# Routed experts after gated attention: ScalarE's copy of the turned tile placed behind the ReLU, and all row statistics behind the weighted sum

## Chip, cores and metric

The kernel runs on one core of a Trainium2 chip. The metric is the time of one execution on the device in microseconds, lower is better. The core has five engines that run their own instruction streams and wait for each other through semaphores: TensorE (PE in the profile; its weight loads are PEld), VectorE (DVE), ScalarE (ACT), GpSimd (POOL) and SyncE (SP), which here only issues DMAs.

## What is computed

Four batches of 1024 rows of 256 numbers go through a gated cross attention over 77 context rows each, and then through a mixture of eight experts, of which each row takes the two with the largest gates:

```python
# x: (4, 1024, 256); context: (4, 77, 192); w1: (8, 256, 1024); w2: (8, 1024, 256)
x1 = layernorm(_layernorm(x), ln1_g, ln1_b);  x2 = layernorm(ctx, ln2_g, ln2_b)
q = x1 @ Wq + bq;  k = x2 @ Wk + bk;  v = x2 @ Wv + bv
attn = softmax(q @ k.T * E ** -0.5)
x = x + tanh(g_xattn) * ((attn @ v) @ Wo + bo)
n = _layernorm(x)
gates = softmax(n @ gate_w + gate_b);  values, chosen = top_k(gates, 2)
hidden = relu(n @ w1[e] + b1[e]);  expert_out[e] = hidden @ w2[e] + b2[e]
x = x + tanh(g_ffn) * sum(values * expert_out[chosen])
```

## The kernel before

A batch has T = 8 tiles of 128 rows. Batches 0 and 1 go through attention first, while the expert weights are loaded and split into a high and a low half of 16 bits. Then the expert loop runs over S = 71 slots; a slot s is 128 rows that were scattered to one expert. Batches 2 and 3 have their attention inside this loop: batch 2 is at step j = s - 1, batch 3 at step j = s - 17, for j from 0 to 14. In step j tile j - 2 is turned and scored, and tile j - 3 attended, so that slots 3 to 11 and 19 to 27 carry attention tiles. The slots around them have the row statistics, the choice of experts and the scatter of rows to HBM.

There is no scheduler. Each engine's order is what its block writes out, and an engine works through it strictly in order. In a slot s:

- TensorE: `turn_rows(s + 2)` turns the rows of a later slot (L1869); `hidden(s + 1)` is the first product (L1886 to L1890); `attention_mid` turns the probabilities of tile j - 3 (L1739) and the rows of tile j - 2 (L1717); `output(s)` is the second product (L1908 to L1910, with two loads of address registers between them); `attention_end` does `scores` of tile j - 2 (L1732) and `attend` of tile j - 3 (L1750). Scores waits for the turned tile in SBUF (`s_xT`) and for the probabilities of the tile before (`s_prT`).
- ScalarE: `softmax_exp` (L813); `rows_T(s + 2)` (L930); eight `h_bias(s + 1)` (L940); `rows_copy` (L808), which copies the turned tile from PSUM to `xT` for scores; two `h_hi(s + 1)` (L949), the ReLU's high half, each after a half of h_sum; `y_scale(s)` (L956), after the last output matmul.
- VectorE: `residual` of the tile attended in the slot before (L1293, after a reciprocal, L1285); `score_in` (L1269) and the negated maximum (L1275); `gate(s + 2)` (L1533, L1534); two `h_sum(s + 1)` (L1541), each after four h_bias; `prob_copy` (L1281); two `h_low(s + 1)` (L1549); `y_sum(s)` (L1556), after y_scale. The row statistics `stats_1` (L1052) of a new batch stand in steps j = 0 and 1, two tiles ahead of y_sum and two behind it; `mean_1` takes all eight.
- GpSimd: `scatter(s)` adds the rows of y_sum to the output in HBM (L703), and one scatter waits for the one before to land; between them it scatters the rows of a batch (L626) and takes roots of variances (L648).

Of the kernel before, what the change touches and what calls it, by code (L numbers as in the profile page):

```python
# [5 lines left out]
def gated_attention_and_routed_experts(  # L6
# [20 lines left out]
    T = L // P  # L27
# [6 lines left out]
    S = (KO * N + E * (P - 1)) // P  # L34
# [24 lines left out]
    with ExitStack() as ctx:  # L59
# [379 lines left out]
        def tile_at(j):  # L439
            return [j] if 0 <= j < T else []  # L440

        def attention_steps(s):
            return [(b, s - AT[b]) for b in range(NB, B) if 0 <= s - AT[b] <= 14]
# [292 lines left out]
        def _(act):  # L736
# [66 lines left out]
            def rows_copy(b, i):  # L803

                act.wait_ge(s_t1, b * T + i + 1)
                if b * T + i >= 2:
                    act.wait_ge(s_sc, b * T + i - 1)
                a.copy(xT[i % 2][:], turned(b, i).rearrange("p (c t) -> p c t", c=ND)).then_inc(s_xT, 1)  # L808
# [15 lines left out]
            def high_rows(b, first, last):  # L824
                act.wait_ge(s_xn, b * T + last)
                if b:
                    act.wait_ge(s_scat, b * KO * T * 16)
                else:
                    act.wait_ge(s_zst, 16)
                a.copy(xe16[:, first:last, 0:D], xb[b % 2][:, first:last, 0:D]).then_inc(s_x16h, last - first)  # L830
# [14 lines left out]
            def gate_exp(b):  # L845
                act.wait_ge(s_lgd, b + 1)
                a.activation(ex[:], lgd[:], ACT.Exp).then_inc(s_ex, 1)
# [61 lines left out]
            def attention_start(s):  # L909
                for b, j in attention_steps(s):  # L910
                    for i in tile_at(j - 3):
                        softmax_exp(b, i)

            def attention_rows(s):
                for b, j in attention_steps(s):
                    for i in tile_at(j - 2):
                        rows_copy(b, i)

            def attention_mid(s):
                for b, j in attention_steps(s):  # L920
                    if j == 12:
                        gate_exp(b)
                    if j in (13, 14):
                        high_rows(b, 4 * (j - 13), 4 * (j - 12))

            def rows_T(s):
                act.wait_ge(g_T, s + 1)
                if s >= 2:
                    act.wait_ge(g_mm1, NHB * (s - 1))
                a.copy(xTh[s % 2], turned_x).then_inc(g_xT, 1)  # L930

            def h_bias(s):
                act.wait_ge(s_tab, 3 * (round_of(s) + 1))
                e = act.value_load(exp_tab[0:1, s:s + 1], min_val=0, max_val=E - 1)
                for c in range(NH):
                    if c % 2 == 0:
                        act.wait_ge(g_mm1, NHB * s + c // 2 + 1)
                    if s and c % (NH // 2) == 0:
                        act.wait_ge(g_hl, 2 * s - 1 + 2 * c // NH)
                    a.activation(hb[:, c * P:(c + 1) * P], bank[c // 2][:, (2 * (c % 2) + 1) * P:2 * (c % 2 + 1) * P],  # L940
                                 ACT.Identity, bias=b1s[:, ds(e * NH + c, 1)]).then_inc(g_tb, 1)

            def h_hi(s):
                for j in range(2):
                    act.wait_ge(g_hb, 2 * s + j + 1)
                    if s >= 2:
                        act.wait_ge(g_mm2, s - 1)
                    half = slice(j * H // 2, (j + 1) * H // 2)
                    a.activation(hh[s % 2][:, half], hb[:, half], ACT.Relu).then_inc(g_hh, 1)  # L949

            def y_scale(s):
                act.wait_ge(g_mm2, s + 1)
                act.wait_ge(g_q, s + 1)
                if s >= 2:
                    act.wait_ge(g_y2, s - 1)
                a.activation(y1[s % 2], summed, ACT.Copy, scale=q[s % U][:, 0:1]).then_inc(g_y1, 1)  # L956
# [9 lines left out]
            for s in range(S):  # L966
                attention_start(s)
                if s + 2 < S:
                    rows_T(s + 2)
                if s + 1 < S:  # L970
                    h_bias(s + 1)
                attention_rows(s)
                if s + 1 < S:
                    h_hi(s + 1)
                attention_mid(s)
                y_scale(s)
# [3 lines left out]
        def _(dve):  # L980
# [67 lines left out]
            def stats_1(b, first, last):  # L1048
                if first == 0:
                    dve.wait_ge(s_x[b % 2], x_landed[b])  # L1050
                for i in range(first, last):
                    v.bn_stats(st[b % 2][:, i, :], xb[b % 2][:, i, 0:D]).then_inc(s_st, 1)  # L1052
# [224 lines left out]
            def prob_copy(b, i):  # L1277
                dve.wait_ge(s_p2, b * T + i + 1)
                if i >= 2:
                    dve.wait_ge(s_o, b * T + i - 1)  # L1280
                v.tensor_copy(prT[i % 2][0:LC, :], prob_T(b, i)).then_inc(s_prT, 1)  # L1281
# [54 lines left out]
            def choose_index(b):  # L1336
                v.memset(tick[:], 0)
                for i in range(T):
                    v.max_index(ix[:, i, :], mx[:, i, :], lg[:, i, :]).then_inc(s_ix, 1)
# [14 lines left out]
            def gates(b):  # L1354
                dve.wait_ge(s_ex, b + 1)
                v.tensor_reduce(gs[:], ex[:], AX.X, ALU.add).then_inc(s_gs, 1)
                v.tensor_tensor(ge[:], ex[:], msk[:], ALU.mult).then_inc(s_ge, 1)
                dve.wait_ge(s_gs, b + 1)
                v.reciprocal(gr[:], gs[:]).then_inc(s_gr, 1)
                dve.wait_ge(s_gr, b + 1)  # L1360
                v.tensor_scalar(gr[:], gr[:], tg[:, 1:2], None, ALU.mult).then_inc(s_gtg, 1)
                dve.wait_ge(s_gtg, b + 1)
                dve.wait_ge(s_ge, b + 1)
                if b:
                    dve.wait_ge(s_scat, b * KO * T * 16)
                else:
                    dve.wait_ge(s_zst, 16)
                v.tensor_tensor(xext[:, :, GC:TC], ge[:], gr[:].rearrange("p (t a) -> p t a", a=1).to_broadcast([P, T, E]),
                                ALU.mult).then_inc(s_gx, 1)
# [96 lines left out]
            def attention_mid(s):  # L1466
                for b, j in attention_steps(s):
                    for i in tile_at(j - 3):
                        prob_copy(b, i)

            def attention_late(s):
                for b, j in attention_steps(s):
                    if j in (0, 1):
                        stats_1(b, 4 * j, 4 * j + 2)
                    if j == 12:
                        choose_index(b)
                    if j == 13:
                        gates(b)
                    if j == 14:
                        low_rows(b, 0, T // 2)  # L1480
                for r in range(2, B):
                    if s == CNT[r] + 2:
                        counts_1(r)

            def attention_end(s):
                if s == CNT[1] + 2:
                    tables(1)
                for b, j in attention_steps(s):
                    if j in (0, 1):
                        stats_1(b, 4 * j + 2, 4 * j + 4)  # L1490
                    if j == 1:
                        mean_1(b)
                    if j == 11:
                        choose_1(b)
                    if j == 12:
                        choose_2(b)
                    if j == 13:
                        places(b)
                    if j == 14:
                        low_rows(b, T // 2, T)  # L1500
                if s == CNT[1]:
                    counts_1(1)
                if s == CNT[1] + 1:
                    counts_2()
                for r in range(2, B):
                    if s == CNT[r] + 2:
                        counts_2()
                    if s == CNT[r] + 3:
                        tables(r)
                if s == CNT[3] + 4:  # L1510
                    partials_1()
                if s == CNT[3] + 5:
                    partials_2()
                if s == CNT[3] + 6:
                    tables(B)
                if s in ROWS:
                    addresses(*ROWS[s])
                if s == CNT[3] + 7:
                    pads()
                if s == CNT[3] + 8:  # L1520
                    pads_place()
# [442 lines left out]
```

## Time and profile before

| | us |
|---|---|
| median of 3 runs | 574.46 (574.19 to 577.2) |
| profiled execution | 577.2, span 575.4 |
| TensorE busy | 511.1 (89%) |
| ScalarE busy | 423.0 (74%) |
| VectorE busy | 409.5 (71%) |
| GpSimd busy | 255.8 (44%) |

The profiled execution is the slowest of the three. TensorE's busy share is an average: it is at 100% in the stretches of 50 us from 400 to 550 us, and at 94 to 99% in those from 150 to 400 us, where attention and experts share the engines. TensorE's clock is granted in full (1.00) from 150 to 550 us.

### The profile page before, as it was taken

What the parts mean: (1) busy time and instruction counts of PE and PEld (TensorE: products, weight loads), DVE (VectorE), ACT (ScalarE), POOL (GpSimd) and SP (SyncE); (2) the same over time, 40 slices, a digit from 0 to 9 for tenths busy, and PEclk for the clock granted to TensorE, in tenths of its full rate; (3) what the DMA queues carried; (4) which work ended last, traced back from release to release, by engine and by line L of the source; (5) the groups of instructions that cost most, each with busy time, mean ns of one, the idle gap of its engine ahead of it and who ended that gap; (6) DMA issues with size and microseconds to landing.
All of it is one profiled execution on the core that took longest, in us unless ns stands there. A gap on an engine that the chain in (4) does not pass through costs nothing.

```text
span 575.4 us, 15500 instructions
## 1 busy us (share of the span) xinstructions
PE 511.1 (89%) x4767; PEld 430.0 (75%) x4767; DVE 409.5 (71%) x1217; ACT 423.0 (74%) x1093; POOL 255.8 (44%) x221
## 2 busy tenths in 40 slices
PE   8957837576999999998999999899999999999991
PEld 4535415335878888887888898789999999999981
DVE  3259797898887768897776898787666666566660
ACT  1659699677756778775677787678888888888870
POOL 3101237742772224867622387763767322323222
PEclk9985575568999999999999999999999999999996
DMA  6999503234633334243433323444333323233121
GB/s 165 368 383 368 203 18 116 81 114 132 155 88 76 76 64 76 38 98 86 102 63 62 65 52 73 101 102 67 75 59 60 49 47 59 39 57 57 22 29 18
DMA packets 47968, 57.06 MB, mean 99 GB/s; under 512 B 7191, under 2 KB 43533, under 8 KB 47759
## 3 DMA queue, kind: packets, MB, share of 16 engines
q1 hardware_dynamic: 32559, 36.60, 21.5%
q0 software_dynamic: 14064, 18.55, 17.7%
q10 hardware_dynamic: 1264, 0.93, 0.5%
q8 instruction: 39, 0.64, 0.5%
q14 instruction: 42, 0.34, 0.2%
HBM read 33.19 MB, written 24.49 MB: 100 GB/s over the span
## 4 chain that ended last, share of the span: by engine, by line
PE 43%; DVE 5%; issue 3%; DMA 2%; POOL 2%; ACT 1%; DVEq 1%; ACTq 0%; POOLq 0%
PE hid L1886 7%; PE bank L1908 7%; PE hid L1890 7%; PE bank L1910 7%; PE bank L1909 7%; PE hid L1889 3%; PE hid L1887 3%; DMA out_dram<-pool,idx 2%; PE bank L1869 2%; DVE pool L1541 1%; POOL out_dram L703 1%; PE bank L1750 1%; PE bank L1732 1%; POOL xs L626 1%; DVE pool L1556 1%
## 5 line engine op out<-in xcount | busy, mean ns | idle before, releaser
L703 POOL DMA_INDIRECT out_dram<-pool,idx x71 | 111.8, 1575 | 193.8 <-DVE idx L1533 87.8
L940 ACT ACTIVATE pool<-hid,b1s 128x128 f32<-128x128 f32 x568 | 167.6, 375 | 10.0 <-PE hid L1890 2.8
L1886 PE MATMUL hid<-pool,w1h 128*128 128x256 f16 x568 | 155.5, 274 | 7.7 <-DVE pool L1541 5.3
L1908 PE MATMUL bank<-w2h,pool 128*128 x568 | 154.8, 273 | 2.7 <-issue 2.1
L1890 PE MATMUL hid<-pool,w1h 128*128 128x256 f16 x568 | 155.4, 274 | 0.0
L1910 PE MATMUL bank<-w2h,pool 128*128 x568 | 154.8, 273 | 0.0
L1909 PE MATMUL bank<-w2l,pool 128*128 x568 | 154.8, 273 | 0.0
L1541 DVE TENSOR_TENSOR pool<-hid,pool 128x512 f32<-128x512 f32 x142 | 95.7, 687 | 61.2 <-ACT pool L940 61.1
L1887 PE MATMUL hid<-pool,w1l 128*128 128x128 f16 x568 | 124.8, 220 | 0.0
L1889 PE MATMUL hid<-pool,w1l 128*128 128x128 f16 x568 | 124.8, 220 | 0.0
L949 ACT ACTIVATE pool<-pool 128x512 f16<-128x512 f32 x142 | 89.3, 638 | 41.2 <-DVE pool L1541 41.2
L1549 DVE SCALAR_TENSOR_TENSOR pool<-pool 128x512 f16<-128x512 f32 x142 | 95.0, 692 | 5.4
L626 POOL DMA_INDIRECT xs<-xext,dest x64 | 71.8, 1122 | 36.6 <-DVE xext L1319 18.5
L1908 PEld LDWEIGHTS bank<-w2h,pool 128*128 128x128 f16 x568 | 55.5, 98 | 10.9 <-issue 4.2
L1886 PEld LDWEIGHTS hid<-pool,w1h 128*128 x568 | 55.7, 98 | 10.5 <-issue 8.7
L1889 PEld LDWEIGHTS hid<-pool,w1l 128*128 x568 | 55.8, 98 | 6.8
L1910 PEld LDWEIGHTS bank<-w2h,pool 128*128 128x128 f16 x568 | 55.6, 98 | 6.4
L1909 PEld LDWEIGHTS bank<-w2l,pool 128*128 128x128 f16 x568 | 55.6, 98 | 6.3
L1887 PEld LDWEIGHTS hid<-pool,w1l 128*128 x568 | 55.7, 98 | 5.7
L1890 PEld LDWEIGHTS hid<-pool,w1h 128*128 x568 | 55.8, 98 | 0.0
L956 ACT ACTIVATE pool<-bank,q 128x256 f32<-128x256 f32 x71 | 33.2, 467 | 18.3 <-PE bank L1910 18.2
L1556 DVE SCALAR_TENSOR_TENSOR pool<-pool,q 128x256 f32<-128x256 f32 x71 | 34.3, 483 | 16.3 <-ACT pool L956 12.4
(276 smaller groups left out, 733.8 us busy)
## 6 DMA issues: line engine op xcount, KB each, us to landing
pool<-xs SPq DMA_DIRECT2D x71, 132.5 KB
pool<-in_L_ffn_w_dram SPq DMA_DIRECT2D x8, 1024.0 KB, 8.5
xb<-in_x_dram SPq DMA_DIRECT2D x3, 1024.0 KB, 11.3
w1h<-in_L_ffn_w_dram SPq DMA_DIRECT2D x2, 1024.0 KB, 10.9
w1l<-in_L_ffn_w_dram SPq DMA_DIRECT2D x2, 1024.0 KB, 11.6
w2h<-in_L_ffn_w_dram SPq DMA_DIRECT2D x2, 1024.0 KB, 13.7
w2l<-in_L_ffn_w_dram SPq DMA_DIRECT2D x2, 1024.0 KB, 12.6
out_dram<-xb SPq DMA_DIRECT2D x2, 1024.0 KB, 4.8
```

The lines of the kernel that those rows point to most:

```text
L703: g.indirect_dma_start(out=out_rows, out_offset=bass.IndirectOffsetOnAxis(ap=idx[s % U][:, 0:1], axis=0), in_=y2[s % 3], in_offset=None, c ...
L940: a.activation(hb[:, c * P:(c + 1) * P], bank[c // 2][:, (2 * (c % 2) + 1) * P:2 * (c % 2 + 1) * P], ACT.Identity, bias=b1s[:, ds(e * NH + ...
L949: a.activation(hh[s % 2][:, half], hb[:, half], ACT.Relu).then_inc(g_hh, 1)
L1541: v.tensor_tensor(part, main, part, ALU.add).then_inc(g_hb, 1)
L1549: v.scalar_tensor_tensor(hl[s % 2][:, half], hb[:, half], 0.0, hh[s % 2][:, half], ALU.max, ALU.subtract).then_inc(g_hl, 1)
L1886: t.matmul(o, wh, xhl, start=True, stop=False)
L1887: t.matmul(o[:, 0:P], wl, xh, start=False, stop=False)
L1889: t.matmul(o[:, 0:P], wl, xh, start=False, stop=False)
L1890: mm = t.matmul(o, wh, xhl, start=False, stop=True)
L1908: t.matmul(o, hh[s % 2][:, hs], wh, start=c == 0, stop=False)
L1909: t.matmul(o, hh[s % 2][:, hs], wl, start=False, stop=False)
L1910: mm = t.matmul(o, hl[s % 2][:, hs], wh, start=False, stop=c == NH - 1)
```

## The change

ScalarE's `rows_copy` moves from between `h_bias` and `h_hi` to behind `h_hi`, ahead of `y_scale`: the helper `attention_rows` is dissolved into `attention_mid`. VectorE's `stats_1` in steps j = 0 and 1 is no longer split around `y_sum`: all four tiles of a step stand behind it. Nothing else moves; the orders of TensorE, GpSimd and SyncE are the same.

```diff
-            def attention_rows(s):
+            def attention_mid(s):
                 for b, j in attention_steps(s):
                     for i in tile_at(j - 2):
                         rows_copy(b, i)
-
-            def attention_mid(s):
-                for b, j in attention_steps(s):
                     if j == 12:
                         gate_exp(b)
...
                 if s + 1 < S:
                     h_bias(s + 1)
-                attention_rows(s)
-                if s + 1 < S:
                     h_hi(s + 1)
                 attention_mid(s)
                 y_scale(s)
...
             def attention_late(s):
                 for b, j in attention_steps(s):
-                    if j in (0, 1):
-                        stats_1(b, 4 * j, 4 * j + 2)
                     if j == 12:
                         choose_index(b)
...
                 for b, j in attention_steps(s):
                     if j in (0, 1):
-                        stats_1(b, 4 * j + 2, 4 * j + 4)
+                        stats_1(b, j * T // 2, (j + 1) * T // 2)
                     if j == 1:
                         mean_1(b)
```

ScalarE in slot 3 before, from its last h_bias on (the same rows come back in the slots 4 to 10 and 19 to 26; `pool` holds the hidden values, `xT` the turned tile):

```order
L940 ACTIVATE pool<-hid,b1s 128x128
L808 COPY xT<-bank 128x256
L949 ACTIVATE pool<-pool 128x512 x2
L956 ACTIVATE pool<-bank,q 128x256
L813 ACTIVATE pr,psum_p<-pr,nms 128x77
```

And in the changed kernel, whose lines stand three lower from here on:

```order
L937 ACTIVATE pool<-hid,b1s 128x128
L946 ACTIVATE pool<-pool 128x512 x2
L808 COPY xT<-bank 128x256
L953 ACTIVATE pool<-bank,q 128x256
L813 ACTIVATE pr,psum_p<-pr,nms 128x77
```

The copy has changed places with the pair of h_hi.

VectorE in slot 2 before, from h_low to the mean (`st` are the statistics, the row with `q` is y_sum, `row_tab` to `prT` the tables of slots):

```order
L1549 SCALAR_TENSOR_TENSOR pool<-pool 128x512 x2
L1052 BN_STATS st<-xb 128x6 x2
L1556 ISA
L1556 SCALAR_TENSOR_TENSOR pool<-pool,q 128x256
L1178 CAST row_tab<-bank 1x16
L1180 TENSOR_SCALAR exp_tab<-row_tab 1x16
L1183 TENSOR_SCALAR exp_tab<-exp_tab 1x16
L1185 TENSOR_SCALAR prT<-exp_tab 1x16
L1052 BN_STATS st<-xb 128x6 x2
L1056 MEMSET tick 128x1
L1058 BN_AGGR mv<-st 128x2 x8
```

And in the changed kernel:

```order
L1542 SCALAR_TENSOR_TENSOR pool<-pool 128x512 x2
L1549 ISA
L1549 SCALAR_TENSOR_TENSOR pool<-pool,q 128x256
L1173 CAST row_tab<-bank 1x16
L1175 TENSOR_SCALAR exp_tab<-row_tab 1x16
L1178 TENSOR_SCALAR exp_tab<-exp_tab 1x16
L1180 TENSOR_SCALAR prT<-exp_tab 1x16
L1047 BN_STATS st<-xb 128x6 x4
L1051 MEMSET tick 128x1
L1053 BN_AGGR mv<-st 128x2 x8
```

Y_sum and the tables come ahead of all four statistics.

TensorE, which waits for the copy, has the same order before and after. Where output ends and the next slot's work begins it stands so (before, slot 7):

```order
L1910 MATMUL bank<-w2h,pool 128x256
L1732 MATMUL bank<-KQ,xT 128x85 x2
L1750 MATMUL bank<-VO,prT 128x264
L1869 MATMUL bank<-ident,pool 128x128 x4
L1886 MATMUL hid<-pool,w1h 128x256
```

## Rows read from the trace of the kernel before

**Rows 1.** Waits of ScalarE and VectorE, 170 to 320 us: total, times, longest.

```profile
ACT pr L813 <- DVE nms L1275: 30.6, 15, 2.7
...
DVE pool L1541 <- ACT pool L940: 22.9, 28, 1.6
```

**Rows 2.** Timeline of ScalarE in slot 7: start, length, engine, line, work.

```profile
190.32 0.42 ACT L808 COPY xT<-bank 128x256 f32<-128x256 f32 x1
190.57 1.29 ACT L949 ACTIVATE pool<-pool 128x512 f16<-128x512 f32 x2
191.77 0.46 ACT L956 ACTIVATE pool<-bank,q 128x256 f32<-128x256 f32 x1
```

**Rows 3.** Timeline of VectorE, slot 7 and the start of slot 8.

```profile
190.51 0.69 DVE L1541 TENSOR_TENSOR pool<-hid,pool 128x512 f32<-128x512 f32 x1 [0.34 <-ACT pool L940]
191.12 0.28 DVE L1281 COPY prT<-bank 77x128 f32<-77x128 f32 x1
...
192.51 0.48 DVE L1556 SCALAR_TENSOR_TENSOR pool<-pool,q 128x256 f32<-128x256 f32 x1
...
193.10 0.49 DVE L1293 SCALAR_TENSOR_TENSOR xb<-bank,rsum,xb 128x264 f32<-128x264 f32 x1
...
197.35 0.69 DVE L1541 TENSOR_TENSOR pool<-hid,pool 128x512 f32<-128x512 f32 x1 [0.34 <-ACT pool L940]
197.96 0.28 DVE L1281 COPY prT<-bank 77x128 f32<-77x128 f32 x1
```

**Rows 4.** Timeline of TensorE at the ends of slots 7 and 8.

```profile
191.42 0.27 PE L1910 MATMUL bank<-w2h,pool 128*128 x1
191.54 0.65 PE L1732 MATMUL bank<-KQ,xT 128*128 128x85 f32 x4
192.02 0.65 PE L1750 MATMUL bank<-VO,prT 77*128 77x264 f32 x2
...
198.21 0.27 PE L1910 MATMUL bank<-w2h,pool 128*128 x1
198.38 0.65 PE L1732 MATMUL bank<-KQ,xT 128*128 128x85 f32 x4
```

**Rows 5.** Timeline of batch 0's attention, where TensorE and VectorE wait.

```profile
46.23 0.36 ACT L808 COPY xT<-hid 128x256 f32<-128x256 f32 x1
46.64 1.15 PE L1732 MATMUL hid<-KQ,xT 128*128 128x85 f32 x4 [1.29 <-ACT xT L808]
...
58.52 1.15 PE L1732 MATMUL hid<-KQ,xT 128*128 128x85 f32 x4
...
59.70 0.30 DVE L1269 SCALAR_TENSOR_TENSOR pr<-hid,rs,cst 128x77 f32<-128x77 f32 x1 [0.75 <-PE hid L1732]
```

**Rows 6.** Timeline of slot 4: output, scores, y_sum, residual.

```profile
168.27 0.27 PE L1908 MATMUL bank<-w2h,pool 128*128 x1 [0.40 <-issue]
...
170.23 0.64 PE L1732 MATMUL bank<-KQ,xT 128*128 128x85 f32 x4
...
171.20 0.47 DVE L1556 SCALAR_TENSOR_TENSOR pool<-pool,q 128x256 f32<-128x256 f32 x1
172.56 0.49 DVE L1293 SCALAR_TENSOR_TENSOR xb<-bank,rsum,xb 128x264 f32<-128x264 f32 x1
```

**Rows 7.** Timeline of slot 3, the first with a copy.

```profile
162.72 0.57 PE L1732 MATMUL bank<-KQ,xT 128*128 128x85 f32 x4
...
164.31 0.46 ACT L956 ACTIVATE pool<-bank,q 128x256 f32<-128x256 f32 x1
165.50 0.29 DVE L1269 SCALAR_TENSOR_TENSOR pr<-bank,rs,cst 128x77 f32<-128x77 f32 x1
...
166.99 2.18 ACT L940 ACTIVATE pool<-hid,b1s 128x128 f32<-128x128 f32 x8
```

**Rows 8.** Timeline of slot 2: y_sum and the scatter that waits for it.

```profile
158.65 0.47 DVE L1556 SCALAR_TENSOR_TENSOR pool<-pool,q 128x256 f32<-128x256 f32 x1
159.88 1.60 POOL L703 DMA_INDIRECT out_dram<-pool,idx  x1 [0.98 <-DVE pool L1556]
```

## The prediction

> **What bounds the kernel now.** The change touches only the slots of the expert loop in which the attention of batches 2 and 3 also runs, so I read the stretch of 170 to 320 us first. The list of waits [rows 1] shows two engines that wait for each other: ScalarE waits 15 times for VectorE's negated maximum (30.6 us in total), VectorE 28 times for ScalarE's bias (22.9 us). Two large waits that point at each other are the sign of a loop. The timelines of one slot, s = 7, show it closed. VectorE starts its second h_sum at 190.51 and the next slot's at 197.35 [rows 3]: a period of 6.84 us. From the first of these on it works without a gap, through prob_copy, the two h_low, y_sum, reciprocal, residual, score_in and the maximum; then ScalarE goes exp, rows_T, eight h_bias, and the last h_bias releases h_sum again. TensorE is a near second: from one scores to the next it takes the same 6.84 us, but 0.17 us lie between the last output matmul and the scores at 198.38, where there are 0.12 at 191.54 [rows 4]. So it has 0.05 us to spare and its own work is 6.79 us. Why it waits there is in the rows as well: scores needs prob_copy, which ends at 197.96 + 0.28 = 198.24 [rows 3], 0.14 before the matmul.
>
> So the loop of VectorE and ScalarE sets the pace with TensorE 0.05 us behind, and what the moved copy does depends on who waits for it. The copy (rows_copy) now runs 190.32 to 190.74 [rows 2]; its reader, scores, starts at 191.54 [rows 4]. It is 0.8 us early.
>
> **Part one: rows_copy behind h_hi, 16 times** (slots 3 to 10 and 19 to 26). What is removed ahead of h_hi is worth nothing. ScalarE's step from copy to h_hi is 0.25 us (190.32 to 190.57), so the first h_hi could start that much sooner. But the second h_hi waits for the second h_sum, which ends at 190.51 + 0.69 = 191.20 in any case, and VectorE, who reads the first h_hi in h_low, is busy with h_sum and prob_copy until about 191.3 [rows 2, 3]. Both ends of the gain are 0.
>
> What is added behind h_hi: the copy now waits in ScalarE's queue for the second h_hi, and so for the second h_sum. It takes the place y_scale had, 191.77 [rows 2], and ends at 192.19. From a copy's end to TensorE's first matmul are 0.05 us (46.23 + 0.36 = 46.59, matmul 46.64 [rows 5]), so scores starts at 192.24, 0.70 us later than now. Attend is queued behind it: 0.48 us on and 0.65 long [rows 4], it starts at 192.72 and ends at 193.37. VectorE's next step, residual, waits for attend; from the end of a matmul to VectorE are 0.03 us (58.52 + 1.15 = 59.67, VectorE at 59.70 [rows 5]). So residual can start at 193.40, and it starts at 193.10 now [rows 3]. The slack was 0.40 us, the delay is 0.70, and **0.30 us** of it land on VectorE, inside the loop, in each such slot. The delay doesn't wash out: the next copy hangs on the next h_sum, which hangs on this residual. The new period is 7.14 us, TensorE (6.79) waits about 0.35 at each scores.
>
> Y_scale is queued behind the copy too. It starts 0.25 after it, at 192.02, or when the output matmuls are done. With TensorE waiting 0.35 ahead of scores, the last of them starts at 192.24 - 0.35 - 0.12 = 191.77 and ends at 192.04, so y_scale runs about 192.08 to 192.54 and y_sum starts 0.07 late, at 192.58. From y_sum to residual are 0.59 (192.51 to 193.10), which makes 193.17, before the 193.40 of attend. This cost is covered, by attend's; it is not a second term.
>
> Which of the 16 pay? Tile 0 (slots 3 and 19) has no attend. In slot 3 scores runs at 162.72 now; after the change it waits for the copy at y_scale's old place, 164.31 [rows 7], which with 0.44 + 0.05 gives 164.80. Its 0.57 us end in time for score_in at 165.50. TensorE's next hidden is late by 2.1 us, but the last pair of h_bias (from 166.99, six steps of 0.26: 168.5) waits for it, and it is done at about 168.3: 164.80 and, by the timeline, 0.4 for scores, 0.2 for turn_rows, 2.6 for hidden and 0.2 for the last matmul's tail. So slot 3 itself costs nothing. In slot 4 the address table stands between y_sum and residual (171.20 to 172.56 [rows 6]), and attend, moved 0.7 us, still ends before 172.56: no cost that way. But TensorE brings slot 3's delay along: 164.80 plus its own 6.79 less one attend, 0.48, puts the next scores at 171.11 instead of 170.23. Then the output matmuls end at about 171.26, y_scale runs 171.30 to 171.76 and y_sum starts at 171.80 instead of 171.20: **0.6 us** once. Its ends are 0 (if TensorE catches up) and 1.0: today TensorE shows a gap of 0.40 us at "issue" in this slot's output [rows 6], behind a wait that goes; if the gap stays, it comes on top. In slots 19 and 20 the same sum ends within 0.1 us of today; I count 0. What is left are slots 5 to 10 and 21 to 26, twelve of one pattern: 12 x 0.30 = **3.6 us**. Ends for one slot: 0.13 (below) and 0.45 (the two latenesses of attend and y_sum add up in part), that is 1.6 to 5.4 us.
>
> A page bears on the 0.42 us. The rows show a copy every 0.25 us of queue but 0.42 long. The Trainium skill, Perfetto Trace Analysis, section Optimizing Scalar/DVE Operations, says that an operation's latency in the profile is about twice the busy time of its access overhead, since the write acknowledgement overlaps with the next instruction. If scores could start when the queue moves on and not when the copy ends, attend's delay would be 0.53 instead of 0.70 and the whole would come to about 2.2 us instead of 4.2; by the row at 46.64, TensorE waits for the end.
>
> **Part two: two bn_stats moved behind y_sum, in four slots** (1, 2, 17, 18). The same eight statistics stand in the same slots; y_sum moves ahead of two of them, whose pair takes 0.66 us of queue. In slot 2, y_sum starts at 158.65 and the scatter that waits for it at 159.88, 0.76 after y_sum's end [rows 8]; it would go at about 159.2. GpSimd's next work there, the root of the variances, waits for the last statistic, and VectorE reaches that at the same time as before. Nobody on VectorE or ScalarE waits for a scatter of the same slot. So: 0, with 4 x 0.66 = 2.6 us of gain as the far end, if the scatters were the chain, and 0.1 of loss. The row tables come 0.66 us sooner in slot 2, for row loads that are needed slots later: 0.
>
> **Sum.** 3.6 + 0.6 + 0 = 4.2 us. The profiled execution took 577.2 us (span 575.4) and would take 581.4; it is the slowest of the three shown. Against their median of 574.46 us the forecast is **578.7 us**. Nothing behind slot 26 gives it back: those slots hang on the same VectorE, and past 366 us TensorE is back to back.
>
> **The rivals.**
> *TensorE's register loads come out of cover.* Each slot loads matmul addresses into registers; after a wait ahead of output, rows 6 show a gap of 0.40 us. If the new wait at scores uncovered as much in each of the 14 slots, TensorE would need 6.79 + 0.40 plus a rest of the wait: about 0.6 us per slot, 8 us, **582.5 us**. Against it: the new wait stands a whole hidden ahead of output, so the loads have time to get ahead again. Chance 0.11.
> *The result is there when the queue moves on:* copies follow each other in 0.25 us and not 0.42, so attend is late by 0.70 - 0.17 = 0.53, of which 0.40 are slack: 12 x 0.13 + 0.6 = 2.2 us, **576.7 us**. The row at 46.64 speaks against it. Chance 0.10.
> *The copy is hidden, not slower.* It decides at 0.40 us: up to that delay of attend, VectorE never waits. If attend's true end were 0.3 us before the modelled one, the cost of all slots would be gone, **574.5 us**. For it: ends of matmuls are modelled. Against it: the 0.03 us in rows 5 fit these ends. Chance 0.06.
> *The scatters bind after all* and the copy is hidden: 574.5 - 2.6 = **571.9 us**, faster. Chance 0.03.
>
> **How the numbers follow.** The forecast has the other 0.70, with a range of its own of 577.3 to 580.8 us. The range given is 575.5 to 582.5: it takes in the forecast, the sooner result and the register loads, and leaves out about 0.1. One half per cent, 2.9 us, is about what a measurement of this kernel can tell from no change. The cases give: slower by more than that 0.79 (the forecast but for its lowest end, and the register loads), within it 0.18, faster 0.03.
>
> **What would show it.** In the slots 5 to 10 of the changed kernel: the copy right behind the second h_hi; scores 0.05 us behind the copy's end, with TensorE idle ahead of it some 0.35 us; attend's end 0.03 before residual, with VectorE idle 0.3 us ahead of residual, where it had none; a period of 7.14 instead of 6.84 us. In slots 11 to 16 and from 366 us on, the pace of before. The forecast is wrong if VectorE has no such idle time (then the copy is hidden), if TensorE has gaps at "issue" in each output (then the registers), or if the slots 1, 2, 17 and 18 get shorter by more than 0.1 us each.

## The result, and the profile after

The changed kernel takes 585.05 us (median of 4 runs, 581.98 to 585.85) beside 575.42 us of the kernel before on the same chip: a ratio of 1.0166, with an interval of 1.0132 to 1.0201. The forecast was slower, 578.7 us, in a range of 575.5 to 582.5. The direction was right, the size was half of what came, and the time lies outside the range. The profiled execution took 585.26 us, its span is 583.5 where it was 575.4: 8.1 us to explain. (The medians lie 9.6 us apart. The profiled execution of the kernel before is the slowest of its four, so the last 1.5 us have no trace that could place them.)

The page of the changed kernel begins (span, then busy time, its share and the number of instructions):

```profile
span 583.5 us, 15500 instructions
...
PE 515.2 (88%) x4767; PEld 433.1 (74%) x4767; DVE 411.4 (71%) x1217; ACT 423.5 (73%) x1093; POOL 256.3 (44%) x221
```

The same instructions; TensorE is busy 4.1 us longer with them, more than VectorE (1.9) or ScalarE (0.5). A pure wait would not add busy time: something made TensorE's work slower.

The lists of waits of TensorE (140 to 340 us) and VectorE (170 to 340 us) of the changed kernel, in the columns of [rows 1]:

```profile
PE bank L1725 <- ACT xT L808: 8.6, 15, 2.6
...
DVE xb L1288 <- PE bank L1743: 2.7, 12, 0.2
...
DVE pool L1549 <- ACT pool L953: 0.8, 1, 0.8
```

All three are new. TensorE waits 15 times for the copy ahead of scores, and VectorE twelve times for attend ahead of residual: twelve is the number of slots that the prediction named. The third is y_sum of slot 4, which waits once for y_scale.

Slot 6 of the changed kernel, which answers to [rows 2], [rows 3] and [rows 4]. Timeline of ScalarE, VectorE and TensorE, lines picked:

```profile
188.39 0.63 ACT L946 ACTIVATE pool<-pool 128x512 f16<-128x512 f32 x1 [0.24 <-DVE pool L1534]
188.93 0.35 ACT L808 COPY xT<-bank 128x256 f32<-128x256 f32 x1
189.18 0.48 ACT L953 ACTIVATE pool<-bank,q 128x256 f32<-128x256 f32 x1
...
187.66 0.69 DVE L1534 TENSOR_TENSOR pool<-hid,pool 128x512 f32<-128x512 f32 x1 [0.34 <-ACT pool L937]
189.82 0.49 DVE L1549 SCALAR_TENSOR_TENSOR pool<-pool,q 128x256 f32<-128x256 f32 x1
190.61 0.49 DVE L1288 SCALAR_TENSOR_TENSOR xb<-bank,rsum,xb 128x264 f32<-128x264 f32 x1 [0.23 <-PE bank L1743]
194.87 0.69 DVE L1534 TENSOR_TENSOR pool<-hid,pool 128x512 f32<-128x512 f32 x1 [0.34 <-ACT pool L937]
...
189.33 0.68 PE L1725 MATMUL bank<-KQ,xT 128*128 128x85 f32 x4 [0.20 <-ACT xT L808]
189.84 0.65 PE L1743 MATMUL bank<-VO,prT 77*128 77x264 f32 x2
```

The chain can be read off: h_sum ends at 188.35, the second h_hi runs from 188.39, the copy ends at 189.28, scores starts at 189.33, attend ends at 190.49, residual starts at 190.61. Residual stood 2.59 us behind the second h_sum before and stands 2.95 behind it now; h_sum follows h_sum after 7.21 us instead of 6.84.

Slots 3 and 4, the counterpart of [rows 7] and [rows 6], timeline of ScalarE and TensorE, lines picked:

```profile
164.32 0.35 ACT L808 COPY xT<-bank 128x256 f32<-128x256 f32 x1
...
164.72 1.15 PE L1725 MATMUL bank<-KQ,xT 128*128 128x85 f32 x4 [2.63 <-ACT xT L808]
165.67 0.63 PE L1862 MATMUL bank<-ident,pool 128*128 128x128 f16 x4
166.10 0.42 PE L1879 MATMUL hid<-pool,w1h 128*128 128x256 f16 x1
...
171.11 0.27 PE L1732 MATMUL bank<-ident,pr 128*77 128x128 f32 x1
...
169.00 0.62 ACT L937 ACTIVATE pool<-hid,b1s 128x128 f32<-128x128 f32 x2 [0.65 <-PE hid L1883]
174.26 0.47 ACT L953 ACTIVATE pool<-bank,q 128x256 f32<-128x256 f32 x1 [0.58 <-PE bank L1903]
```

After the wait of 2.63 us the scores take 1.15 us instead of 0.57, and a hidden matmul 0.42 instead of 0.27. Hidden runs from 166.10 to 171.11, 5.0 us, where the prediction had 2.6. ScalarE, which had no such wait in this slot before, waits for each pair of it. The windows say what it is. Of the changed kernel, 160 to 165, 165 to 168, 168 to 171 and 171 to 175 us: the length, the busy time (instructions) of PE, PEld, DVE, ACT and POOL, then the granted clock, the DMA share and GB/s:

```profile
160.00:165.00 5.00, 2.37 (x21) 1.91 (x19) 4.67 (x19) 1.91 (x5) 3.76 (x3) 0.92 0.24 28
165.00:168.00 3.00, 3.00 (x20) 2.62 (x21) 1.57 (x7) 1.25 (x6) 2.19 (x3) 0.50 0.25 92
168.00:171.00 3.00, 3.00 (x21) 2.38 (x19) 0.69 (x1) 1.59 (x6) 2.30 (x2) 0.50 0.25 89
171.00:175.00 4.00, 4.00 (x37) 3.57 (x36) 2.18 (x5) 2.51 (x6) 0.00 (x0) 1.00 0.28 33
```

And of the kernel before, two of the same stretches:

```profile
165.00:168.00 3.00, 2.37 (x24) 1.74 (x21) 1.41 (x7) 1.84 (x8) 2.18 (x3) 1.00 0.25 90
168.00:171.00 3.00, 2.73 (x24) 2.46 (x25) 2.50 (x5) 2.92 (x9) 2.55 (x2) 1.00 0.25 90
```

TensorE's clock was at 0.50, which is 1.2 GHz, while it worked off hidden(5), and at 1.00, 2.4 GHz, throughout this stretch before. It fell while TensorE was idle: in finer windows of the same trace it is below 1.00 from 164.2 us on, 0.5 us before scores, and back at 1.00 from 171.0.

### The profile page after: what moved, and what is told of

The parts are those of the page before. It is cut to its first block, busy times and chain, and to the rows that moved or that the text cites. A ratio compares the mean times of both kernels' runs of the same rounds, so it can differ in the third digit from the quotient of the medians.

```text
span 583.5 us, 15500 instructions
## 1 busy us (share of the span) xinstructions
PE 515.2 (88%) x4767; PEld 433.1 (74%) x4767; DVE 411.4 (71%) x1217; ACT 423.5 (73%) x1093; POOL 256.3 (44%) x221
## 4 chain that ended last, share of the span: by engine, by line
PE 53%; DVE 19%; ACT 10%; issue 10%; DMA 3%; POOL 2%; DVEq 1%; ACTq 1%; SPq 0%; POOLq 0%
PE hid L1879 8%; PE hid L1883 8%; PE bank L1903 6%; PE bank L1901 6%; PE bank L1902 6%; PE hid L1880 4%; PE hid L1882 4%; DVE pool L1534 4%; ACT pool L937 3%; PE hid L1581 2%; PE bank L1862 2%; PE bank L1725 2%; DVE w1l L1032 2%; DMA out_dram<-pool,idx 2%; PE bank L1743 1%
```

## Where the 8.1 us lie, slot by slot

One row stands for a slot in every trace: the start of y_sum. The time from one to the next is the slot's period. Worked out from these rows of five traces, in us (executions 2 and 3 are two more of the changed kernel, and the last column is the changed kernel with its long waits filled; both below):

| slots | before | changed | changed, execution 2 | execution 3 | waits filled |
|---|---|---|---|---|---|
| 1 to 3 | 19.10 | 19.40 | 19.32 | 19.40 | 19.34 |
| 4 | 6.09 | **9.69** | **8.32** | 6.67 | 6.67 |
| 5 to 10 | 41.84 | 43.67 | 43.72 | 43.68 | 43.74 |
| 11 | 6.86 | 7.05 | 7.07 | 7.05 | 7.04 |
| 12 to 16 | 31.88 | 31.89 | 31.88 | 31.89 | 31.93 |
| 17 to 19 | 17.72 | 17.85 | 17.86 | 17.86 | 17.86 |
| 20 | 6.80 | 6.80 | **8.32** | **8.33** | 6.67 |
| 21 to 26 | 42.03 | 43.96 | 44.06 | 44.03 | 44.10 |
| 27 | 6.83 | 7.03 | 7.05 | 7.05 | 7.04 |

Two kinds of cost show. The steady one (5 to 10 and 21 to 26) comes to 3.8 to 4.0 us and is there in every execution. The other sits in slots 4 and 20 and comes and goes: 3.0 us in slot 4, or 1.65, or nothing over the 6.67 us that lateness alone gives; in slot 20 8.32 us, or 6.67 to 6.80. The price goes with how long the clock stayed low: from 164.2 to 171.0 us in the profiled execution, which paid 3.0, and from 164.5 to 167.9 in execution 2, which paid 1.65. The rows of the changed column add up to 8.2 us more than before; slot 0 comes 0.2 us sooner and the slots from 28 on take 0.1 us more, which gives the 8.1.

## The experiments

Theory: a loop term of 0.35 us in twelve slots, a lateness of 0.6 us in slot 4, and a clock term behind the waits of slots 3 and 19. The rivals were that the statistics carry the rest, that all copies share the cost evenly, and that a long wait costs by its length alone. Measured times are medians; each ratio is against the kernel before on the same chip, with its interval.

**The copy alone.**

```diff
-                attention_rows(s)
                 if s + 1 < S:
                     h_hi(s + 1)
+                attention_rows(s)
                 attention_mid(s)
```

> The kernel before with rows_copy behind h_hi in all 16 slots; the statistics stay split around y_sum. Clock theory: the wait of TensorE at scores in slot 3, which was 2.63 us long in the changed kernel, lets its clock fall to the lower level for hidden(5), and this alone makes about 3.6 us; the steady slots give 0.35 each. If the clock falls here too, the kernel is about 8 us slower than before, as the changed kernel is (583 to 585). Rival, the statistics matter: y_sum 0.66 us sooner in slots 1 and 2 lets TensorE come to the wait sooner and makes it longer; without that the wait is about 2.1 us, the clock holds in slot 3, and the kernel is only 4.5 us slower than before (about 580).

Measured: 584.98 us beside 576.14, 1.0167 (1.0136 to 1.0197). The whole loss is the copy's. The wait in slot 3 was indeed shorter, 1.81 us (so the moved statistics lengthen it to the 2.63 of the changed kernel), and the rival was half right in that; but the clock fell behind it nevertheless, 0.9 us after scores had begun, and behind the one of 1.93 us in slot 19 too. Windows of this kernel, 165 to 168, 168 to 171 and 275 to 280 us:

```profile
165.00:168.00 3.00, 3.00 (x25) 2.53 (x25) 1.55 (x7) 1.54 (x6) 2.13 (x3) 0.60 0.25 90
168.00:171.00 3.00, 3.00 (x29) 2.65 (x28) 0.94 (x2) 2.15 (x7) 2.36 (x2) 0.83 0.25 90
...
275.00:280.00 5.00, 5.00 (x43) 4.33 (x42) 1.80 (x7) 3.16 (x11) 4.09 (x4) 0.67 0.23 83
```

**The statistics alone.**

```diff
-                    if j in (0, 1):
-                        stats_1(b, 4 * j, 4 * j + 2)
...
-                        stats_1(b, 4 * j + 2, 4 * j + 4)
+                        stats_1(b, j * T // 2, (j + 1) * T // 2)
```

> The kernel before with all four statistics of a step behind y_sum; rows_copy stays ahead of h_hi. The prediction's term for this is 0: y_sum runs up to 0.8 us sooner in slots 1, 2, 17 and 18 and nothing behind them moves, so 575 us, within 1 us of before. Rival, this part carries the missing 4 us: 579.

Measured: 576.05 us beside 576.14, 1.0001 (0.9986 to 1.0016). The term is 0. Y_sum does come 0.7 us sooner in slots 1, 2, 17 and 18, and slots 3 and 19 give it all back.

**All copies late but that of slot 3.**

```diff
+            def first_copy(s):
+                if s == 3:
+                    rows_copy(2, 0)
...
                     for i in tile_at(j - 2):
-                        rows_copy(b, i)
+                        if s != 3:
+                            rows_copy(b, i)
...
                     h_bias(s + 1)
+                    first_copy(s)
                     h_hi(s + 1)
```

> The changed kernel, but in slot 3 alone rows_copy stands ahead of h_hi again. Clock theory: TensorE has no long wait in slot 3, the granted clock stays 1.00, and 3.6 to 3.9 us of the 8.1 go away: 4.2 to 4.5 us slower than before, about 579.5. Rival, the 16 copies share the cost evenly: one copy less gives 0.5 us back, about 584.

Measured: 580.89 us beside 576.14, 1.0123 (1.0085 to 1.0162), and six runs that lie in two groups: four from 579.17 to 581.06, two at 585.65 and 585.86. One copy out of 16 took back 4 us of the median (584.98 with all of them late, on the same chip). With six runs each the intervals of the two ratios overlap, so the trace has to decide against the even share, and it does: slot 4 takes 6.26 us where it took 9.69, and slots 5 to 10 keep their 43.67. In the profiled execution the clock stayed at 1.00 in slots 4 and 20. That the two long runs are those with a fall in slot 20 is an inference: a timed run leaves no trace, and 5 us is more than the 1.65 seen there.

**The copy of slot 3 late, and no other.**

```diff
-                attention_rows(s)
+                if s != 3:
+                    attention_rows(s)
                 if s + 1 < S:
                     h_hi(s + 1)
+                if s == 3:
+                    attention_rows(s)
```

> The kernel before, with rows_copy behind h_hi in slot 3 alone. Clock theory: if the wait lowers the clock here, this one moved copy costs 3 to 4 us, about 579; the twelve slots 5 to 10 and 21 to 26 keep their period of 6.84 us. Rival, plain lateness: TensorE is late by the wait and the clock stays 1.00, so the cost is 0.6 us, about 576.

Measured: 576.4 us beside 576.14, 1.0018 (0.9995 to 1.0041). Neither side is refuted by the median: nine of the twelve runs lie at 577.1 or below, three at 578.4 to 579.8. Runs as long as these three stand among those of the kernel before too (579.63 is its longest), so the times don't say whether the clock fell in them. The profiled execution is one without a fall. TensorE waited and the clock held (waits, and a window):

```profile
PE bank L1735 <- ACT xT L808: 1.8, 1, 1.8
...
165.00:168.00 3.00, 3.00 (x40) 2.83 (x38) 1.25 (x7) 2.06 (x8) 2.39 (x3) 1.00 0.37 134
```

In it slot 4 takes 6.68 us, 0.59 more than before: the lateness term, alone and at full clock, as the prediction had it (0.6).

**The waits filled.** In slots 3 and 19 TensorE multiplies constants while it waits, ten times and eight times.

```diff
                 for b, j in attention_steps(s):
+                    if j == 2:
+                        if b == NB:
+                            pe.wait_ge(s_x1, b * T)
+                        else:
+                            pe.wait_ge(s_prT, b * T)
+                        for _ in range(10 if b == NB else 8):
+                            t.matmul(bank[6][:], ones16[:], ones16[:].rearrange("p (a n) -> p a n", a=1).to_broadcast([P, 4, P]),
+                                     start=True, stop=True)
                     for i in tile_at(j - 2):
                         scores(b, i)
```

> The changed kernel, with matmuls on constants into the free bank of scores in slots 3 and 19, ten and eight of 0.22 us, while TensorE waits for the copy of tile 0. They change no time that anything waits for; TensorE only isn't idle there. Clock theory: the granted clock stays 1.00 from slot 3 to slot 30 in every execution, what is left is 12 x 0.35 + 0.6 for slot 4, 4.8 us over before, 581 us, and the spread between executions shrinks. Rival, TensorE's wait costs by its length and not by the clock: no change from the changed kernel, 585.

Measured: 580.98 us beside 575.05, 1.009 (1.006 to 1.012); the eight runs lie within 2.2 us, 579.87 to 582.03. The filler, the rest of the wait, and the windows:

```profile
162.66 2.32 PE L1823 MATMUL bank<-ones 128*128 128x512 f16 x10
165.44 0.68 PE L1725 MATMUL bank<-KQ,xT 128*128 128x85 f32 x4 [0.46 <-ACT xT L808]
...
165.00:168.00 3.00, 2.56 (x31) 2.43 (x32) 2.22 (x8) 1.76 (x7) 2.39 (x3) 1.00 0.25 90
168.00:171.00 3.00, 3.00 (x32) 2.76 (x31) 1.65 (x4) 2.76 (x10) 2.39 (x3) 1.00 0.25 90
```

Scores starts 0.50 us before y_sum of slot 3 here as in the changed kernel, so what waits for it waits as long, and 18 matmuls whose results nobody reads make the kernel 4 us faster. This decides between length and clock: the wait cost by what it did to the clock. Of the 4 us the slots of the three executions above account for 1.65 to 3.3; the rest is not placed.

**The copy between the halves of h_hi** (kernel before).

```diff
-            def h_hi(s):
-                for j in range(2):
+            def h_hi(s, halves=(0, 1)):
+                for j in halves:
...
+                if s + 1 < S:
+                    h_hi(s + 1, (0,))
                 attention_rows(s)
                 if s + 1 < S:
-                    h_hi(s + 1)
+                    h_hi(s + 1, (1,))
```

> The kernel before, with rows_copy between the two halves of h_hi. By my account the first half costs the copy 0.6 us and the second half 0.7 more, since only the second waits for the second h_sum. Then the copy ends at about 0.8 us before its place in the changed kernel, attend is late by less than its slack of 0.40 us, and the steady slots keep 6.84 us: 576, the same as before; in slots 3 and 19, where both halves of h_hi are late, the wait of TensorE is some 0.6 us shorter than in the changed kernel. Rival, each step of h_hi ahead of the copy costs the same: half of the steady part, 2.1 us, 578.

Measured: 576.18 us beside 575.05, 1.0007 (0.9986 to 1.0028), the same as before. In slot 7 of its trace (ScalarE, then TensorE):

```profile
189.60 0.68 ACT L949 ACTIVATE pool<-pool 128x512 f16<-128x512 f32 x1
190.12 0.42 ACT L808 COPY xT<-bank 128x256 f32<-128x256 f32 x1
190.52 0.63 ACT L949 ACTIVATE pool<-pool 128x512 f16<-128x512 f32 x1
...
190.82 0.65 PE L1734 MATMUL bank<-KQ,xT 128*128 128x85 f32 x4
```

The copy ends 0.28 us ahead of scores, and TensorE's waits for it in slots 3 and 19 are 1.22 and 1.25 us. Of the pair that the change moved the copy behind, only the second half costs: in these slots the first runs right behind the last h_bias, and only the second is held up by VectorE's h_sum (0.24 us of idle time ahead of it at 188.39 in the changed kernel).

**rows_T ahead of softmax_exp,** in the changed kernel and in the one before.

```diff
-                attention_start(s)
                 if s + 2 < S:
                     rows_T(s + 2)
+                attention_start(s)
```

> The changed kernel, with ScalarE's rows_T(s + 2) ahead of softmax_exp. ScalarE waits some 2 us there for VectorE's maximum, so this takes 0.5 us of work out of the loop of the two engines. Loop theory: the loop gets 0.5 us of room, the 0.35 us per slot vanish in it, and the twelve slots run at TensorE's own 6.8 us instead of 7.19: 4.2 us off, 581 if the clock falls once as in most executions. Rival, TensorE bound by its late scores: nothing changes, 585.

Measured: 580.52 us beside 575.05, 1.0081 (1.0055 to 1.0107). Slots 7 to 10 take 6.94 to 6.97 us instead of 7.16 to 7.21, and slots 5 to 11 and 21 to 27 together 2.7 us less than in the changed kernel, of the 4.1 that they had lost. So TensorE's late scores alone were not the bound. The rest is a wait that I had called covered; waits of VectorE in this kernel:

```profile
DVE pool L1549 <- ACT pool L953: 3.8, 11, 0.8
...
DVE xb L1288 <- PE bank L1743: 0.7, 3, 0.2
```

With room in the loop, residual no longer waits for attend, and y_sum waits 0.3 us for y_scale instead, since TensorE ends output late: y_scale starts 0.04 us behind the last output matmul.

> The kernel before with rows_T(s + 2) ahead of softmax_exp. TensorE's own work, 6.79 us, is the bound right behind the loop's 6.84, so the steady slots gain 0.05 us each, and slots 4 and 20, where TensorE waits for the exponential, gain or lose a few tenths: 575 to 576, within 1 us of before. Rival, the slots are bound by the loop alone: 12 x 0.5 = 6 us faster, 570.

Measured: 573.36 us beside 575.05, 0.9963 (0.9941 to 0.9985): faster than both kernels, and by more than I expected. The slots 6 to 10 take 6.65 to 6.71 us with no wait of TensorE between output and scores, so its own work is 6.70 and not 6.79 us; most of the difference is scores, which takes 0.57 us here and 0.65 in [rows 4]. TensorE then sets the pace, and the 6 us of the rival aren't reached. ScalarE's waits in it, 170 to 320 us, against [rows 1]:

```profile
ACT pr L813 <- DVE nms L1275: 11.0, 15, 1.4
ACT pool L930 <- PE bank L1869: 9.3, 15, 0.7
```

**Both remedies in the changed kernel.** The diffs of the filled waits and of rows_T together.

> The changed kernel with both remedies: constants' matmuls in TensorE's waits of slots 3 and 19, and rows_T ahead of softmax_exp. If the clock and the loop are two separate terms, both go: the clock's 3 to 4 us and most of the loop's 4.2 us, of which 0.1 us per slot was left when rows_T alone was moved. What stays is slot 4's 0.6 us and about 1.2: 577, 2 us over before. If they are one effect seen twice, the second remedy brings nothing over the first, 581.

Measured: 578.48 us beside 575.82, 1.0053 (1.0032 to 1.0075). Of the changed kernel's 1.66% two thirds are gone, more than either remedy takes alone (to 0.90% and 0.81%), so they aren't one effect seen twice. But it is short of the sum of the two, and 1.5 us over what I expected: rows_T alone took 4.5 us off the median, and only 2.7 of them lie in the loop's slots. Why the rest went there is open; fewer falls of the clock would fit.

**The changed kernel again, in two more executions.** No edit.

> The changed kernel once more, for the clock in slots 3 to 4 and 19 to 20 in another execution. Clock theory: TensorE waits about 2 us or more in slot 3 and 1.9 in slot 19; the granted clock falls to 0.5 behind the first in most executions, behind the second in some, and an execution without a fall takes 581, with one 584 to 585, with two 588.

> The changed kernel a third time, with the same expectation: by the clock theory its time goes with the number of falls, 581, 584 to 585 or 588. By a rival in which the extra time has another cause, the time is about 585 whatever the clock does.

Measured: 584.7 and 584.83 us. TensorE waited 2.60 and 1.85 us in execution 2 and 2.68 and 1.86 in execution 3. The clock fell at both waits in execution 2 and at the second alone in execution 3, whose slot 4 took 6.67 us. Windows of execution 3:

```profile
168.00:171.00 3.00, 3.00 (x35) 2.78 (x33) 1.17 (x4) 3.00 (x12) 2.39 (x3) 1.00 0.34 123
...
275.00:280.00 5.00, 5.00 (x40) 4.18 (x38) 1.66 (x4) 3.81 (x12) 3.88 (x4) 0.68 0.23 83
```

The slots follow the clock, as the table shows. The totals don't follow the number of falls as I expected: two falls took 584.7 us and not 588, and by the totals alone the rival's 585 fits both. Execution 3 with one fall isn't 1.65 us faster than execution 2 with two, as its y_sum of slot 0 was already 1.8 us later, before any slot that the change touches.

## Why the prediction was wrong

*The bound* was read rightly: the loop of VectorE and ScalarE, TensorE just behind it. TensorE's own work was put at 6.79 us and is 6.70.

*The steady slots:* the mechanism, the place and the number of slots held (twelve waits of residual for attend). Each cost 0.35 us instead of 0.30. The term that was too small is the release: residual starts 0.12 us behind attend's modelled end and not 0.03, which had been read in batch 0, where scores took 1.15 us and the clock was low. (Two smaller misses nearly cancel: the copy took 0.35 us and not 0.42, attend came 0.51 us behind scores and not 0.48.) The first slot of each row of six costs less (0.15 and 0.18 us), and slots 11 and 27, to which I gave nothing, 0.2 each. Together 4.1 us where 3.6 stood. The rival by which the result counts from the queue's step is out: TensorE waited for the copy's end, 0.05 us behind it, in this trace too.

*The lateness in slot 4,* 0.6 us: measured 0.58 and 0.59 where the clock held.

*The failed step* is the sentence on slot 3, that TensorE's next hidden is late by 2.1 us and costs nothing, since it is done at 168.3. It counted "2.6 for hidden", the length at full clock, behind the longest idle time that TensorE would have had in the slots with attention. Hidden took 5.0 us and ended at 171.1. No term and no rival stood for the clock, neither here nor behind the wait of slot 19. What the other slots lost is 4.1 us (above), 0.6 in slot 4 by lateness and 0.4 in slots 1 to 3 and 17 to 19, to which I gave nothing: 5.1 to 5.2 us. The clock adds 1.65 to 3.3 by the falls of an execution, 3.0 in the profiled one, which makes its 8.1. Without a fall, in the kernel with filled waits, the cost is 5.9 us by the medians: the forecast of 4.2 would have been low, but its range would have held.

*The statistics:* 0, as forecast. *The register loads* did not come out of cover (0.8 us at "issue" on the output line, 2.1 before). *The hidden copy* (the rival by which it costs nothing) is refuted by the twelve waits; *the faster case* by the statistics alone.

## What to carry to other kernels

When a sum makes an engine wait, ask two things: who is behind it in the loop, and, on TensorE, at what clock it goes on afterwards; a wait that is covered can still slow the work behind it. Ask it of the single longest new wait before you ask it of the many short ones. In a queue, it isn't how many operations an instruction is moved behind that counts but which of them waits for another engine: behind the first h_hi the copy was free, behind the second it cost 0.35 us in most of the twelve slots.

## What the runs showed of the hardware

Seven traces have waits of 1.8 to 2.7 us that were not filled, in slot 3, slot 19 or both, twelve in all:

| kernel | slot 3: wait in us, clock | slot 19: wait in us, clock |
|---|---|---|
| changed | 2.63, fell | 1.85, stayed |
| changed, execution 2 | 2.60, fell | 1.85, fell |
| changed, execution 3 | 2.68, stayed | 1.86, fell |
| copy alone | 1.81, fell | 1.93, fell |
| all but slot 3 | | 1.85, stayed |
| slot 3 only | 1.84, stayed | |
| changed, rows_T first | 2.52, fell | 1.85, stayed |

Seven times the granted clock went to 0.50 for a while, five times it stayed at 1.00. In this range the length of the wait doesn't tell which: the longest is among those that left the clock alone, the shortest among those that did not. Nor is the moment the same: it fell 0.5 us before scores began in the changed kernel, and 0.9 us after in the one with the copy alone. At the waits of 1.22 and 1.25 us of the kernel with the copy between the halves, and at the four filled ones, it stayed at 1.00. TensorE: Matmul & The Clock Gate, in the Trainium skill (Part 1: The HAM clock gate), says that the array's clock is set by how busy TensorE has lately been, and that the point at which it rises varies from run to run; the traces agree with the first, and show such a variation for the fall, with 9.69, 8.32 and 6.67 us for the same slot.

ScalarE's copy took 0.35 us behind the second h_hi, and 0.42 both where it was [rows 2] and between the halves; what makes the difference was not tried.
